# Issuing every third weight load from GpSimd's queue in an attention and LoRA-MoE layer on eight cores

## The chip, the cores and the metric

The kernel runs on all 8 cores of one Trainium2 chip. Every core takes 1024 of the 8192 rows (tokens) and all of the weights, and no core speaks to another. The metric is the device time of the slowest core, in microseconds (us).

## The reference

All arithmetic is float32. For x of 8192 x 2048, with attention over the 16 heads of one token:

```python
q = (x @ Wq.T).reshape(B, S, 16, 128)     # k and v likewise
scores = jnp.einsum('bshd,bsgd->bshg', q, k) / math.sqrt(128)
out = jnp.einsum('bshg,bsgd->bshd', softmax(scores), v).reshape(B, S, 2048)
x = layernorm(x + out @ Wo.T)
result = jnp.einsum('bsd,od->bso', x, base_w) + base_b
gate = ...                                # top 2 of 8 experts, renormalised
mid = jnp.einsum('nd,edr->ner', x, lora_A) * gate[:, :, None]
x = layernorm(x + result + 2.0 * jnp.einsum('ner,erd->nd', mid, lora_B))
```

## The kernel before

Each core works through two tiles of 512 tokens, one after the other. A tile goes through: the three products q, k and v (`stream_gemm`, L171), attention in 16 groups of 32 tokens (L345 to L458), the product wo (L480), a first layer norm (`gen_ln`, L633), the router and its gates (L646 to L702), the LoRA product (L707), the product bw with the base weights (L761) and a second layer norm that stores the output (L771).

A product streams a 2048 x 2048 weight matrix from HBM. It is cut into 64 slices of 128 x 512 floats (256 KB): four quarters of the output columns (`q`) by 16 blocks of the input (`ki`). To reach float32 accuracy with TensorE's fp32r matmuls, both sides are split into a high and a low part. For each slice:

- a DMA loads the weights into one of three raw buffers (L192);
- ScalarE casts them to the high part `whi` (L198), and VectorE subtracts it to give the low part `wlo` (L201);
- ScalarE casts the block of the input to `xsp` (L207), VectorE subtracts for its low part (L210);
- TensorE does 12 matmuls in 3 groups of 4: high by high (L233), high by low (L240), low by high (L249), into four PSUM banks.

The raw buffers are taken in turn by `wri = wcount % 3`, and `wcount` runs on through all ten products. `wri` 0 and 1 are the buffers wraw0 and wraw1; `wri` 2 is a piece of another tensor that is free just then (bufB for q, avT for k and v, bufA for wo and bw). A load waits until the low subtraction of the slice three before, the last reader of its buffer, is done. There are two `whi` and two `wlo`, so the casts run two slices ahead of TensorE at most. Each raw buffer has its own semaphore (wa, wb, wc).

The program is written once, and each engine executes its own instructions strictly in the order in which `emit` is called; waits hold up whatever is behind them on the same engine. All weight loads, the input loads and the mask are issued by SyncE (SP). GpSimd (POOL) does nothing but DMAs:

- the router's weights and bias, rwT and rb2 (L461, L466), which wait for the end of attention;
- the base bias bb and the LoRA weights laT (L636, L639), which wait for the end of the first layer norm;
- lbF (L756), which waits until TensorE has finished the LoRA product and the transposes of the gates, since it goes where laT was;
- the four stores of a tile's output (L581), each of which waits for its normalisation (L573).

Of the kernel before, what the change touches and what calls it, by code (L numbers as in the profile page):

```python
# [23 lines left out]
def build_nc(shard_t, tile_t):  # L24
# [23 lines left out]
    with contextlib.ExitStack() as ctx:  # L48
# [82 lines left out]
        def program(eng_name, E):  # L131
# [6 lines left out]
            def emit(engine, fn, waits=(), inc=None, by=1):  # L138
                if inc is not None:
                    cnt[inc] += by  # L140
                if engine == eng_name and E is not None:
                    for s, v in waits:
                        if v > 0:
                            E.wait_ge(sem[s], v)
                    r = fn(E)
                    if inc is not None:
                        r.then_inc(sem[inc], by)
                return cnt[inc] if inc is not None else None
# [22 lines left out]
            def stream_gemm(wsrc, rhs_of_kc, evac, rhs_wait=(), bias_first=None,  # L171
# [4 lines left out]
                for q in range(4):  # L176
                    oc0 = q * 4
                    banks = [(q % 2) * 4 + j for j in range(4)]
                    last_bank = {}
                    for ki in range(KC):  # L180
                        kc = ki
                        wbi = (q * KC + ki) % 2
                        wri = wcount[0] % 3
                        wcount[0] += 1
                        wr_ap = wrawB[wri][:] if wri < 2 else w2ap
# [3 lines left out]
                        if wri == 2 and not s2_used[0]:  # L189
                            dw += list(w2wait)  # L190
                            s2_used[0] = True
                        emit("sync", lambda e, kc=kc, oc0=oc0, wr_ap=wr_ap:  # L192
                             e.dma_start(out=wr_ap,
                                         in_=wsrc(kc, oc0, 4)),
                             waits=dw, inc=wsem, by=16)
# [98 lines left out]
            for tile in range(n_tiles):  # L294
# [15 lines left out]
                def mk_evac(dstbuf, guard=None):  # L310
                    first = [True]

                    def ev(e, oc, ps):
# [7 lines left out]
                     waits=[("lx", x_ld), ("ld", consts_ld)])  # L321
                xw = [("lx", x_ld)]
                stream_gemm(w_slice(d_wq), xrhs, mk_evac(bufA, bufA_guard),
                            rhs_wait=xw, w2ap=bufB[:, 0:512],
                            w2wait=([("pe", cnt["pe"])] if tile else []))
                stream_gemm(w_slice(d_wk), xrhs, mk_evac(bufB, bufB_guard),
                            rhs_wait=xw, w2ap=avT[:, 0:512],
                            w2wait=([("st", cnt["st"]), ("su", cnt["su"])]
                                    if tile else []))
                qk_dv = cnt["dv"]  # L330

                stream_gemm(w_slice(d_wv), xrhs, mk_evac(bufC, bufC_guard),
                            rhs_wait=xw, w2ap=avT[:, 0:512])
                v_dv = cnt["dv"]
# [513 lines left out]
```

How the kernel before makes its waits and increments, by code:

```python
            def emit(engine, fn, waits=(), inc=None, by=1):  # L138
                if inc is not None:
                    cnt[inc] += by
                if engine == eng_name and E is not None:
                    for s, v in waits:
                        if v > 0:
                            E.wait_ge(sem[s], v)
                    r = fn(E)
                    if inc is not None:
                        r.then_inc(sem[inc], by)
                return cnt[inc] if inc is not None else None
```

## Time and profile before

| | us |
|---|---|
| two runs | 2440.0, 2478.54 |
| their median | 2459.27 |
| the profiled execution | 2438.29 |
| its span, slowest core | 2436.5 |
| spans of the eight cores | 2428.3 to 2436.5 |
| TensorE busy | 2189.4 (90%) |
| VectorE busy | 1195.8 (49%) |
| ScalarE busy | 854.8 (35%) |
| DMA, mean rate | 78 GB/s |

Busy time is from the first to the last moment of instructions on the engine. Matmuls are pipelined, so that busy TensorE is not TensorE at its peak. Instructions that issue DMAs do not count as busy. "From issue to landing" is the time from a DMA's issue until its semaphore shows it done.

### The profile page before, as it was taken

To read this page: it belongs to the slowest core of one execution; us is meant where nothing else is said; L and a number is where in the kernel's file an instruction comes from. 1 tells how busy PE (TensorE), PEld (TensorE's weight loads), DVE (VectorE), ACT (ScalarE), POOL (GpSimd) and SP (SyncE) were. 2 spreads that over 40 slices of the span, in tenths; PEclk is the share of its full clock that TensorE was granted. 3 is DMA by queue.
4 is the path that set the end of the run, shared out by engine and by line. 5 is a ranking of instruction groups with operands and counts; after the bars stand their busy time and mean duration, and the time that the engine had idled before them with its cause. 6 is when DMAs were issued, how large, how long until landed. Compare 5 with 4: busy or idle time off the path is not lost.

```text
span 2436.5 us, 33346 instructions; the slowest of 8 cores (2428.3 to 2436.5 us)
## 1 busy us (share of the span) xinstructions
PE 2189.4 (90%) x9040; PEld 1591.5 (65%) x9040; DVE 1195.8 (49%) x2144; ACT 854.8 (35%) x1568; POOL 12.6 (1%) x22
## 2 busy tenths in 40 slices
PE   5998999999899986999789999989998999779995
PEld 4666666666776663666566666666667776536664
DVE  2444444455564455444445544454446545544444
ACT  2333333333343332233333333333334433313333
POOL 0000000000000000000000000000000000000000
PEclk9999999999999997999889999999999999889997
DMA  4232333232113320322442222222320222112222
GB/s 135 83 84 76 83 84 85 77 84 81 48 45 87 83 65 18 91 78 79 138 117 83 83 78 85 85 77 79 87 83 28 66 83 87 44 39 88 82 80 81
DMA packets 99601, 191.26 MB, mean 78 GB/s; under 512 B 11136, under 2 KB 11552, under 8 KB 98144
## 3 DMA queue, kind: packets, MB, share of 16 engines
q1 hardware_dynamic: 97216, 176.40, 25.0%
q0 software_dynamic: 2208, 12.73, 1.6%
q8 instruction: 83, 1.36, 0.2%
q14 instruction: 94, 0.77, 0.1%
HBM read 180.70 MB, written 8.39 MB: 78 GB/s over the span
## 4 chain that ended last, share of the span: by engine, by line
PE 84%; DVE 6%; issue 5%; ACT 2%; DMA 1%; SPq 0%; DVEq 0%; ACTq 0%; POOL 0%; POOLq 0%
PE pb L233 30%; PE pb L240 23%; PE pb L249 23%; DVE xsp L210 1%; PE pb L709 1%; PE pb L509 1%; PE pb L650 1%; PE pb L356 1%; PE pb L406 1%; PE pb L747 1%; PE pb L597 1%; PE pb L390 1%; ACT pb L538 1%; DVE wlo L201 1%; DVE bufC L314 1%
## 5 line engine op out<-in xcount | busy, mean ns | idle before, releaser
L233 PE MATMUL pb<-xsp,whi 128*128 128x512 f32 x2560 | 754.1, 416 | 134.9 <-DVE xsp L210 80.1
L233 PEld LDWEIGHTS pb<-xsp,whi 128*128 128x128 f32 x2560 | 435.5, 189 | 441.3 <-issue 383.6
L240 PE MATMUL pb<-xsp,whi 128*128 128x512 f32 x2560 | 695.6, 394 | 0.0
L249 PE MATMUL pb<-xsp,wlo 128*128 128x512 f32 x2560 | 688.5, 391 | 0.0
L198 ACT CAST whi<-wraw 128x512 fp32r<-128x512 f32 x427 | 266.0, 623 | 877.9 <-PE pb L249 856.6
L240 PEld LDWEIGHTS pb<-xsp,whi 128*128 128x128 f32 x2560 | 485.1, 189 | 111.2
L249 PEld LDWEIGHTS pb<-xsp,wlo 128*128 128x128 f32 x2560 | 483.1, 189 | 106.0
L201 DVE TENSOR_TENSOR wlo<-wraw,whi 128x512 fp32r<-128x512 f32 x427 | 295.1, 691 | 406.7 <-PE pb L233 335.2
L210 DVE TENSOR_TENSOR xsp<-xTs,xsp 128x512 fp32r<-128x512 f32 x384 | 265.6, 692 | 281.3 <-PE pb L240 268.1
L207 ACT CAST xsp<-xTs 128x512 fp32r<-128x512 f32 x384 | 236.9, 617 | 0.0
L210 DVE TENSOR_TENSOR xsp<-bufB,xsp 128x512 fp32r<-128x512 f32 x128 | 88.6, 692 | 104.5 <-PE pb L240 93.1
L210 DVE TENSOR_TENSOR xsp<-avT,xsp 128x512 fp32r<-128x512 f32 x128 | 88.6, 692 | 93.1 <-PE pb L240 88.3
L198 ACT CAST whi<-bufA 128x512 fp32r<-128x512 f32 x85 | 53.0, 623 | 182.9 <-PE pb L249 172.2
L198 ACT CAST whi<-avT 128x512 fp32r<-128x512 f32 x85 | 53.0, 623 | 174.7 <-PE pb L249 174.7
L201 DVE TENSOR_TENSOR wlo<-bufA,whi 128x512 fp32r<-128x512 f32 x85 | 58.8, 692 | 79.5 <-PE pb L233 67.9
L201 DVE TENSOR_TENSOR wlo<-avT,whi 128x512 fp32r<-128x512 f32 x85 | 58.7, 691 | 72.6 <-PE pb L233 66.0
L207 ACT CAST xsp<-avT 128x512 fp32r<-128x512 f32 x128 | 79.1, 618 | 3.6 <-DVE avT L431 3.6
L207 ACT CAST xsp<-bufB 128x512 fp32r<-128x512 f32 x128 | 79.0, 617 | 0.0
L198 ACT CAST whi<-bufB 128x512 fp32r<-128x512 f32 x43 | 26.8, 623 | 90.0 <-PE pb L249 86.9
L538 ACT ACTIVATE pb<-SH 128x512 f32<-128x512 f32 x48 | 28.9, 603 | 80.7 <-DVE SH L516 76.3
L509 PE MATMUL pb<-i128s,bufC 128*128 128x128 f32 x128 | 25.8, 364 | 29.7 <-DVE avT L516 13.9
L597 PE MATMUL pb<-i128s,SH 128*128 128x128 f32 x128 | 26.7, 377 | 27.2 <-DVE bufB L604 26.8
(98 smaller groups left out, 914.9 us busy)
## 6 DMA issues: line engine op xcount, KB each, us to landing
wraw<-wkT SPq DMA_DIRECT2D x86, 256.0 KB, 3.0
wraw<-bwT SPq DMA_DIRECT2D x86, 256.0 KB, 2.7
wraw<-wqT SPq DMA_DIRECT2D x85, 256.0 KB, 3.2
wraw<-wvT SPq DMA_DIRECT2D x85, 256.0 KB, 3.0
wraw<-woT SPq DMA_DIRECT2D x85, 256.0 KB, 2.8
bufB<-wqT SPq DMA_DIRECT2D x43, 256.0 KB, 3.2
avT<-wvT SPq DMA_DIRECT2D x43, 256.0 KB, 2.9
bufA<-woT SPq DMA_DIRECT2D x43, 256.0 KB, 2.7
```

What stands on the lines that cost most here:

```text
L198: e.copy(out=whiB[wbi][:].bitcast(F32R), in_=wr_ap),
L201: e.tensor_sub(wloB[wbi][:].bitcast(F32R), wr_ap, whiB[wbi][:].bitcast(F32R)),
L207: e.copy(out=xhiB[wbi].bitcast(F32R), in_=rhs_of_kc(kc)),
L210: e.tensor_sub(xloB[wbi].bitcast(F32R), rhs_of_kc(kc), xhiB[wbi].bitcast(F32R)),
L233: e.matmul(pb[b][0:128, 0:T], whiB[wbi][:].bitcast(F32R)[:, j * 128:(j + 1) * 128], xhiB[wbi].bitcast(F32R), start=st, stop=False),
L240: e.matmul(pb[b][0:128, 0:T], whiB[wbi][:].bitcast(F32R)[:, j * 128:(j + 1) * 128], xloB[wbi].bitcast(F32R), start=False, stop=False),
L249: e.matmul(pb[b][0:128, 0:T], wloB[wbi][:].bitcast(F32R)[:, j * 128:(j + 1) * 128], xhiB[wbi].bitcast(F32R), start=False, stop=sp),
L314: return e.tensor_copy(dstbuf[:].rearrange("p (t h) -> p t h", h=NH)[:, :, oc], ps)
L356: e.matmul(pb[pbS[i]][0:128, j * 128:(j + 1) * 128], bufA[:, c0:c0 + 128], bufB[:, c0:c0 + 128], start=(j == 0), stop=(j == 3)),
L509: e.matmul(pb[bnk][0:128, (kc % 4) * 128:(kc % 4) * 128 + 128], src[:, kc * T + c * 128: kc * T + c * 128 + 128], i128[:], is_transpose=Tr ...
L538: e.activation(out=pb[sqb][0:128, 0:512], in_=xt[:, q4 * 512:(q4 + 1) * 512], func=AF.Square, accum_out=s2q[si][:, q4:q4 + 1]),
L597: e.matmul(pb[bnk][0:128, (kc % 4) * 128:(kc % 4) * 128 + 128], xt[:, kc * 128:(kc + 1) * 128], i128[:], is_transpose=True, start=(kc % 4 ...
```

## The change

Loads into wraw1 are issued by GpSimd instead of SyncE. The buffer, its semaphore, its wait and the place in the program text stay the same. One line is added, so that what was line 193 and below has a number one higher.

```diff
                         if wri == 2 and not s2_used[0]:
                             dw += list(w2wait)
                             s2_used[0] = True
-                        emit("sync", lambda e, kc=kc, oc0=oc0, wr_ap=wr_ap:
+                        dq = "gpsimd" if wri == 1 else "sync"
+                        emit(dq, lambda e, kc=kc, oc0=oc0, wr_ap=wr_ap:
                              e.dma_start(out=wr_ap,
                                          in_=wsrc(kc, oc0, 4)),
                              waits=dw, inc=wsem, by=16)
```

On GpSimd, from the end of attention in the first tile to the stores of that tile, this is the row before (cb is the tile that holds rwT, ARENA holds rb2, SH holds bb, laT, lbF and the first two output blocks):

```order
L461 DMA cb<-rwT 128x16x8 [waits dv,pe,se]
L466 DMA ARENA<-rb 8x1
L636 DMA SH<-bb 128x16 [waits dv,pe]
L639 DMA SH<-laT 128x16x128 [waits pe,dv]
L756 DMA SH<-lbF 128x2048 [waits pe]
L581 DMA out<-SH 128x2048 [waits dv] x2
L581 DMA out<-avT 128x2048 [waits dv] x2
```

And this is the same stretch of GpSimd in the changed kernel, with the v product ahead of it and the q product of the second tile behind:

```order
L194 DMA wraw<-wvT 128x512 [waits dv] x21
L462 DMA cb<-rwT 128x16x8 [waits dv,pe,se]
L467 DMA ARENA<-rb 8x1
L194 DMA wraw<-woT 128x512 [waits dv] x21
L637 DMA SH<-bb 128x16 [waits dv,pe]
L640 DMA SH<-laT 128x16x128 [waits pe,dv]
L757 DMA SH<-lbF 128x2048 [waits pe]
L194 DMA wraw<-bwT 128x512 [waits dv] x22
L582 DMA out<-SH 128x2048 [waits dv] x2
L582 DMA out<-avT 128x2048 [waits dv] x2
L194 DMA wraw<-wqT 128x512 [waits dv] x21
```

The first wraw1 loads of wo now stand behind rwT and rb2, those of bw behind lbF, and those of the next tile's q behind the four stores.

At the start of the program SyncE's queue was this before:

```order
L158 DMA i128s<-id 128x128
L158 DMA i8s<-id 8x8
L301 DMA xTs<-xT 128x512 x16
L193 DMA wraw<-wqT 128x512 x2
L193 DMA bufB<-wqT 128x512
L193 DMA wraw<-wqT 128x512 [waits dv] x2
L193 DMA bufB<-wqT 128x512 [waits dv]
```

In the changed kernel it is this:

```order
L158 DMA i128s<-id 128x128
L158 DMA i8s<-id 8x8
L302 DMA xTs<-xT 128x512 x16
L194 DMA wraw<-wqT 128x512
L194 DMA bufB<-wqT 128x512
L194 DMA wraw<-wqT 128x512 [waits dv]
L194 DMA bufB<-wqT 128x512 [waits dv]
```

Of each pair of loads into wraw0 and wraw1 the second is gone; it is GpSimd's first DMA now, and has no wait.

## Rows read from the trace of the kernel before

**Rows 1.** The page: the chain that ended last, by engine.

```profile
PE 84%; DVE 6%; issue 5%; ACT 2%; DMA 1%; SPq 0%; DVEq 0%; ACTq 0%; POOL 0%; POOLq 0%
```

**Rows 2.** Timeline, k product, 300 to 316: start, us, engine, line, tiles, [idle before].

```profile
300.07 0.69 DVE L201 TENSOR_TENSOR wlo<-avT,whi 128x512 fp32r<-128x512 f32 x1 [1.00 <-PE pb L233]
...
300.86 0.33 SPq L193 DMA_DIRECT2D avT<-wkT  x1
...
301.40 0.69 DVE L210 TENSOR_TENSOR xsp<-xTs,xsp 128x512 fp32r<-128x512 f32 x1 [0.64 <-PE pb L240]
...
302.24 1.16 PE L233 MATMUL pb<-xsp,whi 128*128 128x512 f32 x4
...
305.27 1.16 PE L233 MATMUL pb<-xsp,whi 128*128 128x512 f32 x4
...
308.36 0.63 ACT L198 CAST whi<-avT 128x512 fp32r<-128x512 f32 x1 [1.89 <-PE pb L249]
```

**Rows 3.** DMAs, us from issue to landing: all of L193, then GpSimd's by window.

```profile
DMA to landing us min/median/max: 2.4/2.8/9.6
...
ARENA<-rb POOLq DMA_DIRECT2D x1, 0.0 KB, 5.4
...
SH<-laT POOLq DMA_DIRECT2D x1, 1024.0 KB, 8.4
...
SH<-lbF POOLq DMA_DIRECT2D x1, 1024.0 KB, 6.2
```

**Rows 4.** Windows (last column GB/s) and timeline, from 0 to 21 us.

```profile
0.00:20.40 20.40, 0.00 (x0) 0.00 (x0) 0.10 (x2) 0.02 (x1) 0.20 (x4) 1.00 0.82 244
...
20.38 1.28 ACT L198 ACT_TABLE_LOAD   x1 [20.38 <-DMA wraw<-wqT]
```

**Rows 5.** Timeline: GpSimd's DMAs, and the normalisation ahead of one.

```profile
698.97 1.31 POOL L461 DMA_DIRECT2D cb<-rwT  x1 [698.27 <-ACT xsp L207]
700.27 0.52 POOL L466 DMA_DIRECT2D ARENA<-rb  x1
...
985.93 0.55 POOL L756 DMA_DIRECT2D SH<-lbF  x1 [35.62 <-PE pb L233]
...
1225.30 1.35 DVE L573 TENSOR_SCALAR avT<-avT,muvb,rstdb 128x2048 f32<-128x2048 f32 x1
1227.20 0.53 POOL L581 DMA_DIRECT2D out<-avT  x1 [6.83 <-DVE avT L573]
...
1904.40 0.51 POOL L466 DMA_DIRECT2D ARENA<-rb  x1
...
2188.67 0.55 POOL L756 DMA_DIRECT2D SH<-lbF  x1 [34.93 <-PE pb L233]
```

**Rows 6.** Timeline at the starts of wo and bw, both tiles.

```profile
699.17 0.69 DVE L210 TENSOR_TENSOR xsp<-avT,xsp 128x512 fp32r<-128x512 f32 x1 [0.40 <-ACT xsp L207]
...
704.78 1.16 PE L233 MATMUL pb<-xsp,whi 128*128 128x512 f32 x4
...
985.13 1.18 PE L233 MATMUL pb<-xsp,whi 128*128 128x512 f32 x4
...
1909.46 0.62 ACT L198 CAST whi<-wraw 128x512 fp32r<-128x512 f32 x1 [5.14 <-PE pb L249]
...
2190.90 1.16 PE L233 MATMUL pb<-xsp,whi 128*128 128x512 f32 x4
```

**Rows 7.** Timeline at two restarts of TensorE: k in tile 0, q in tile 1.

```profile
230.97 2.04 PE L233 MATMUL pb<-xsp,whi 128*128 128x512 f32 x4 [4.78 <-DVE wlo L201]
...
1228.04 0.62 ACT L198 CAST whi<-bufB 128x512 fp32r<-128x512 f32 x1 [3.08 <-DMA bufB<-wqT]
...
1230.69 2.05 PE L233 MATMUL pb<-xsp,whi 128*128 128x512 f32 x4 [8.71 <-ACT xsp L207]
...
1235.88 1.09 PE L233 MATMUL pb<-xsp,whi 128*128 128x512 f32 x4
1236.14 0.62 ACT L198 CAST whi<-wraw 128x512 fp32r<-128x512 f32 x1 [5.92 <-PE pb L249]
```

## The prediction

> **What bounds the kernel now.** I read the page first, then its chain of waits, then stretches of the timeline: first the steady part of a matrix product, then each place where the GpSimd queue already has work. The span of the slowest core is 2436.5 us inside an execution of 2438.29 us (both in the table of times). The chain is 84% TensorE [rows 1]; vector work is 6% and DMA 1%. So a change of queue for a weight load matters only where it makes TensorE wait.
>
> In the steady stretch [rows 2] one slice is twelve matmuls and lasts 3.03 us (302.24 to 305.27). The subtraction that is the last reader of a weight buffer starts at 300.07 and ends at 300.76; SyncE issues the next load into that buffer at 300.86, and the cast that needs it starts at 308.36. So a load has 7.5 us from issue to need, and the loads on SyncE land in 2.8 us by the median [rows 3]. About 4.7 us of cover is left over. The weights are not late in the steady part, so there is nothing there for a second queue to win. Another thing is tight: the subtraction for the low half of the input, L210, ends at 302.09, only 0.15 us before the next slice starts [rows 2].
>
> The only load that TensorE's path waits for at any length is the very first (20.38 us, [rows 4]), with 244 GB/s flowing, mostly input tiles.
>
> **What the change does.** The slices are numbered through all ten products: 2 tiles x 5 products x 64 = 640. Those whose number leaves 1 on division by 3 use wraw1, 213 of them; their loads go from SyncE's queue to GpSimd's, in place. Nothing is added or dropped: 213 x 256 KB change queue. On SyncE the others keep their order and their waits. On GpSimd each new load stands behind whatever was emitted there before it, and those instructions have long waits. Which slice of a product is wraw1's first follows from 64 leaving 1 on division by 3: tile 0, slices 1, 0, 2, 1, 0 for q, k, v, wo, bw; tile 1, slices 2, 1, 0, 2, 1.
>
> **Steady part: 0 us.** GpSimd starts a DMA some 0.55 us after what it waited for: the normalisation ends at 1225.30 + 1.35 = 1226.65, the store is issued at 1227.20 [rows 5]. SyncE needs 0.1. So 7.0 us are left of the 7.5. No 256 KB load on this queue is in the trace. From below SyncE's 2.8 us stands, from above GpSimd's slowest, 8.4 us for a 1 MB load in 512-byte rows; the 1 MB load in 8 KB rows took 6.2 us [rows 3]. With a quarter of the bytes of either, a load should take less than 6.2, so I take it as hidden, with 1 to 3 us to spare. What is hidden costs nothing; if the cover went, each of 213 loads would cost what it is late.
>
> The Trainium skill has a rule against such a move (page "SBUF — State Buffer", section "Who interferes with whom"): a VectorE instruction in a two-port mode locks GpSimd out of the port through which it writes DMA descriptors. The trace has one instruction at double rate, L573, with 2048 elements in 1.35 us [rows 5] against 512 in 0.69 for L210 [rows 2]; it is in the layer norms, and no new load is issued during one. By the rule the sum would therefore stay as it is. The same section says that VectorE with two SBUF inputs contends with GpSimd only when the latter reads SBUF; L201 and L210 have two. That is the rival "tight subtraction" below, and the trace has one row for it: L210 at 699.17 took 0.69 us [rows 6] while GpSimd was issuing a DMA from 698.97 to 700.27, the time it always takes.
>
> **Restarts.** Two prices occur in all of the places below. From the start of the high cast to the first matmul of its slice: 1228.04 to 1230.69, 2.65 us, with 0.05 for the semaphore 2.7 [rows 7]. And the clock: after an idle of 8.71 us a slice took 1230.69 to 1235.88, 5.19 instead of 3.03, its first four matmuls 2.05 us; after one of 4.78 us, behind a long full-rate run, the first four also took 2.04 [rows 7], where 1.17 is usual [rows 2]. So a new idle of over 4 us costs another 2.2. The queue is served in order: the tiny rb2 load, issued after the router's, still took 5.4 us [rows 3]. So I land a wraw1 load 1.0 us after the DMA ahead of it (256 KB at the 244 GB/s of [rows 4] is 1.07; a faster stretch would give less).
>
> **bw product, tile 0.** wraw1 is slice 0. Before, its load was issued during the wo product and cast long ahead, and TensorE went on at 985.13 without a gap [rows 6]. Now it stands behind bb, laT and lbF; lbF waits for TensorE to finish the LoRA products and is issued at 985.93 [rows 5], landing 6.2 later at 992.1; wraw1 lands at 993.1, the product starts at 995.8. That is 10.7 late, with the clock 12.9 us. From below (2.8 us after its own issue at 986.5, no clock term) 6.9; from above (8.4 us) 12.5 + 2.2 = 14.7.
>
> **bw product, tile 1.** Slice 1. lbF is issued at 2188.67 [rows 5]; wraw1 lands at 2195.9, slice 1 starts at 2198.6 instead of 2190.90 [rows 6]: 7.7, with the clock 9.9 us. From below 2189.2 + 2.8 + 2.7 = 2194.7, 3.8; from above 9.4 + 2.2 = 11.6.
>
> **wo product, tile 0.** Slice 1, behind the router's load and rb2, which wait for the end of attention. rb2 is issued at 700.27 [rows 5] and lands at 705.7, wraw1 at 706.7; slice 1 starts at 709.4 instead of 704.78 [rows 6]: 4.6, and as that idle is about as long as the 4.78 of [rows 7], with the clock 6.8 us. From below 700.8 + 2.8 + 2.7 = 706.3, 1.5; from above 7.1 + 2.2 = 9.3.
>
> **wo product, tile 1.** Slice 2. rb2 is issued at 1904.40 [rows 5]; wraw1 lands at 1910.8, while its cast began at 1909.46 [rows 6]. 1.3 late, part of which the distance from cast to matmul takes up: 1.0 us; from 0 to 3.8 + 2.2 = 6.0.
>
> **q product, tile 1.** Slice 2, behind the four output stores, the last issued at 1227.20 [rows 5]. At 6.2 + 1.0 it lands at 1234.4; its cast starts at 1236.14 [rows 7]. Hidden by 1.7 us: 0, from -1 (slice 0's load has one fewer beside it) to 0.
>
> **Start.** GpSimd's first load has no wait and moves among the input loads, ahead of wraw0, which the first cast waits for [rows 4]: 256 KB more at 244 GB/s, 1.0 us, from 0 to 1.1.
>
> The k and v products follow a product without any other GpSimd DMA between: 0. The stores and loads that were on GpSimd before stand behind weight loads that are issued well before: 0. SyncE gets 213 fewer DMAs, and nothing waited for its issue: 0.
>
> **Sum.** 12.9 + 9.9 + 6.8 + 1.0 + 0 + 1.0 = 31.6, from 12 (6.9 + 3.8 + 1.5 + 0 - 1 + 0 = 11.2) to 43 (14.7 + 11.6 + 9.3 + 6.0 + 0 + 1.1 = 42.7). The profiled execution took 2438.29; with 31.6 it is 2469.9, about 2470, or 1.3% more, and 2450 to 2481 by the bounds. The median shown, 2459.27, is the mean of 2440.0 and 2478.54; the profile stands by the first, and I count from it. 2% of 2438 is 48.8 us, about what a measurement of this kernel can tell from no change, so the forecast is slower but within 2%.
>
> **Rivals.**
> Slow queue. Landing in the steady part takes more than 7.0 us on GpSimd, and every third slice waits. It decides from 7.0 us on: at 8.4 us, 213 x 1.4 = 298 us, some 2770 with the placements; at 7.3 us 64 us, some 2535. For it: 8.4 and 6.2 us in [rows 3]. Against it: those moved four times the bytes. Chance 0.05.
> Tight subtraction, the one on the other side of 2%. A new load is issued 0.55 us after L201 ends, just when L210 runs; L210 has 0.15 us to spare [rows 2]. If issuing a DMA holds VectorE for its 0.55 us, 213 x 0.4 = 85 us come on top: 2470 + 85 = 2555. It decides from a delay of 0.15 us, and of 0.23 us for the verdict. For it: the coincidence falls on 213 slices. Against it: the row at 699.17 [rows 6]. Chance 0.06.
> Covered anyway. The loads behind lbF and rb2 land almost beside them, the clock doesn't fall, and the loss is 12 us or less: about 2448. For it: the 2.8 us of SyncE. Against it: 5.4 us for a load of a few bytes. Chance 0.08.
> Freed SyncE. Taking a third of its DMAs away makes the rest land sooner, as the first load (20.38) or the one before 1228.04 waits for that. Worth at most a few us, about 2436; over 2% is excluded by the chain's 1% of DMA [rows 1]. The Trainium skill ("DMA: Bandwidth & Descriptors", "Issuing engines are not separate dma queues") says in the same sense that several issuing engines save only sequencer time. Chance 0.01.
>
> **How the numbers follow.** Forecast 0.80, of it 0.02 over 2%; slow queue 0.05, tight subtraction 0.06, covered 0.08, freed 0.01. Slower by over 2%: 0.05 + 0.06 + 0.02 = 0.13; faster by over 2%: 0.01 for the unforeseen; within 0.86. The range takes the forecast's 2450 to 2481 and reaches some way toward the covered case and the two slow ones: 2447 to 2495.
>
> **What the profile after would show.** GpSimd has 213 more DMAs that land in 3 to 6 us. Slices keep 3.03 us and L210 0.69. ACT waits for DMA at bw slice 0 of tile 0 and slice 1 of tile 1 for some 8 to 10 us from lbF's issue to the cast, and at wo slice 1 of tile 0 for under 5 us; each time the following four matmuls take about 2.05 us. I am wrong if slices in mid-product last over 3.1 us, if GpSimd's landings pass 7 us, or if the bw product of tile 0 starts within 6 us of lbF's issue.

## The result, and the profile after

The changed kernel took 2467.96 us by the median of nine runs (2465.3 to 2552.87), the kernel before 2440.2 us by the median of eight on the same chip. The ratio is 1.0114 [1.0101, 1.0128]: slower by 1.1%, inside the 2% that were called "no change", where the forecast was 2470 us. Runs in which some cores were granted a lower clock make the long upper ends of the ranges; they are left out of the ratios, and such cores out of the stage times, here and below.

The profiled execution took 2468.71 us, 30.4 more than the one before. Its page begins so (the chain's line answers to [rows 1]; then one group and the loads into wraw from either queue):

```profile
span 2467.2 us, 33346 instructions; the slowest of 8 cores (2453.5 to 2467.2 us)
...
q1 hardware_dynamic: 66544, 120.55, 16.1%
q0 software_dynamic: 19248, 68.58, 9.0%
...
PE 83%; DVE 6%; issue 5%; ACT 2%; DMA 1%; SPq 0%; DVEq 0%; ACTq 0%; POOL 0%; POOLq 0%
...
L211 DVE TENSOR_TENSOR xsp<-xTs,xsp 128x512 fp32r<-128x512 f32 x384 | 265.7, 692 | 281.8 <-PE pb L241 268.4
...
wraw<-wkT POOLq DMA_DIRECT2D x43, 256.0 KB, 3.2
wraw<-wkT SPq DMA_DIRECT2D x43, 256.0 KB, 2.8
...
wraw<-wvT POOLq DMA_DIRECT2D x43, 256.0 KB, 3.4
```

68.6 MB now go through GpSimd's queue (q0; 12.7 before), and its 256 KB loads of k and v land after 3.2 and 3.4 us by the median on this core, where SyncE's into wraw took 2.8 for k. The chain hardly differs from [rows 1], and the groups don't either: 1% of time is not seen there. It is seen when the start of each stage is compared, core by core. The means over the eight cores of the profiled executions:

| from ... to ... | before | after | more |
|---|---|---|---|
| span's start to the first matmul | 23.56 | 25.64 | 2.1 |
| q, k, v and attention, tile 0 | 676.02 | 676.82 | 0.8 |
| wo, tile 0 (to the layer norm's transposes) | 219.30 | 221.83 | 2.5 |
| layer norm, router, LoRA, bw, tile 0 | 285.52 | 297.41 | 11.9 |
| second norm of tile 0; q, k, v and attention, tile 1 | 697.91 | 697.11 | -0.8 |
| wo, tile 1 | 217.76 | 217.88 | 0.1 |
| layer norm to bw, tile 1 | 285.89 | 293.19 | 7.3 |
| second norm of tile 1 and the last store | 27.84 | 30.32 | 2.5 |

The sum is 26.4 us for the mean core. (The slowest core is another one in the two executions, so the spans differ by 30.7.) Between executions a stage that nothing was done to moves by up to 1.5 us: in e4 below, where no load moves, the stage of bw in tile 0 took 284.00 us. Terms under that are read from single rows and not from this table. Nearly all of it lies at the stages that the forecast named. In mid-product nothing has changed; this is the timeline of core 7 after, in the k product, to be laid beside [rows 2]:

```profile
304.86 1.16 PE L234 MATMUL pb<-xsp,whi 128*128 128x512 f32 x4
...
307.88 1.16 PE L234 MATMUL pb<-xsp,whi 128*128 128x512 f32 x4
...
309.98 0.54 POOL L194 DMA_DIRECT2D wraw<-wkT  x1 [8.55 <-DVE wlo L202]
310.08 0.69 DVE L211 TENSOR_TENSOR xsp<-xTs,xsp 128x512 fp32r<-128x512 f32 x1 [0.66 <-PE pb L241]
310.92 1.17 PE L234 MATMUL pb<-xsp,whi 128*128 128x512 f32 x4
```

A slice lasts 3.02 and 3.04 us, also the one in which GpSimd issues its load. The subtraction L211 runs beside that issue (310.08 against 309.98) and takes the usual 0.69 us; over all 384 the mean is 692 ns (the page above). This is the rival "tight subtraction", refuted in one view. The same timeline at the starts of wo (703 to 711) and bw (993 to 1008) of tile 0, its last slice (1206 to 1209), and bw of tile 1 (2208 to 2222):

```profile
702.90 0.52 POOL L467 DMA_DIRECT2D ARENA<-rb  x1
...
703.41 0.55 POOL L194 DMA_DIRECT2D wraw<-woT  x1
...
708.45 0.62 ACT L199 CAST whi<-wraw 128x512 fp32r<-128x512 f32 x1 [6.64 <-DMA wraw<-woT]
...
710.68 2.04 PE L234 MATMUL pb<-xsp,whi 128*128 128x512 f32 x4 [2.96 <-ACT xsp L208]
...
993.18 0.55 POOL L757 DMA_DIRECT2D SH<-lbF  x1 [32.92 <-PE pb L722]
993.72 0.54 POOL L194 DMA_DIRECT2D wraw<-bwT  x1
1000.42 0.62 ACT L199 CAST whi<-wraw 128x512 fp32r<-128x512 f32 x1 [22.02 <-DMA wraw<-bwT]
...
1003.08 2.04 PE L234 MATMUL pb<-xsp,whi 128*128 128x512 f32 x4 [10.46 <-ACT xsp L208]
...
1007.77 1.17 PE L234 MATMUL pb<-xsp,whi 128*128 128x512 f32 x4
...
1206.60 0.62 ACT L199 CAST whi<-wraw 128x512 fp32r<-128x512 f32 x1 [4.03 <-PE pb L241]
...
1208.84 1.15 PE L234 MATMUL pb<-xsp,whi 128*128 128x512 f32 x4 [1.46 <-DVE xsp L211]
...
2208.71 0.55 POOL L757 DMA_DIRECT2D SH<-lbF  x1 [33.18 <-PE pb L234]
...
2209.25 0.54 POOL L194 DMA_DIRECT2D wraw<-bwT  x1
...
2214.66 0.62 ACT L199 CAST whi<-wraw 128x512 fp32r<-128x512 f32 x1 [20.34 <-DMA wraw<-bwT]
...
2216.89 2.05 PE L234 MATMUL pb<-xsp,whi 128*128 128x512 f32 x4 [5.60 <-ACT xsp L208]
...
2222.03 1.09 PE L234 MATMUL pb<-xsp,whi 128*128 128x512 f32 x4
```

Read each as a relay. A DMA of the old kind is issued late, because it waits for a stage to end; the weight load is issued 0.51 to 0.54 us later, though its buffer has been free for long; the cast waits for its landing, and TensorE for the cast. Before, TensorE went on at the second and the fourth place without a gap [rows 6]; now it stands for 10.46 and 5.60 us, and the slice behind the gap takes 4.69 and 5.14 us instead of 3.03, since the clock has fallen. The granted clock is the third number from the end in these windows of the same core, behind the gaps at wo and bw (0.50 is 1.2 GHz; in mid-product, from 302 to 314, it is 1.00, which is 2.4 GHz):

```profile
710.68:715.90 5.22, 5.22 (x12) 4.09 (x13) 1.15 (x2) 0.00 (x0) 0.35 (x1) 0.50 0.42 100
1003.08:1007.77 4.69, 4.69 (x12) 3.42 (x13) 0.72 (x2) 0.00 (x0) 0.00 (x0) 0.61 0.48 115
```

In the waits of this core the two places are one line. Its 42.4 us are the 22.02 and 20.34 for which ScalarE stood idle before the two casts, and most of that cost nothing; the 10.46 and 5.60 in TensorE's rows are what counts:

```profile
ACT whi L199 <- DMA wraw<-bwT: 42.4, 2, 22.0
```

The row at 1208.84 was not foreseen. It is the last slice of bw in tile 0.

### The profile page after: what moved, and what is told of

The parts are those of the page before. It is cut to its first block, busy times and chain, and to the rows that moved or that the text cites. A ratio compares the mean times of both kernels' runs of the same rounds, so it can differ in the third digit from the quotient of the medians.

```text
span 2467.2 us, 33346 instructions; the slowest of 8 cores (2453.5 to 2467.2 us)
## 1 busy us (share of the span) xinstructions
PE 2198.0 (89%) x9040; PEld 1598.5 (65%) x9040; DVE 1195.9 (48%) x2144; ACT 855.0 (35%) x1568; POOL 127.0 (5%) x235
## 2 busy tenths in 40 slices
DMA packets 85970, 191.27 MB, mean 78 GB/s; under 512 B 11136, under 2 KB 11552, under 8 KB 84512
## 4 chain that ended last, share of the span: by engine, by line
PE 83%; DVE 6%; issue 5%; ACT 2%; DMA 1%; SPq 0%; DVEq 0%; ACTq 0%; POOL 0%; POOLq 0%
PE pb L234 29%; PE pb L241 23%; PE pb L250 22%; DVE xsp L211 1%; PE pb L710 1%; PE pb L510 1%; PE pb L651 1%; PE pb L407 1%; PE pb L357 1%; PE pb L748 1%; PE pb L598 1%; PE pb L391 1%; DVE wlo L202 1%; ACT pb L539 1%; ACT xsp L208 1%
## 5 line engine op out<-in xcount | busy, mean ns | idle before, releaser
L234 PE MATMUL pb<-xsp,whi 128*128 128x512 f32 x2560 | 757.3, 418 | 156.6 <-DVE xsp L211 86.4
L234 PEld LDWEIGHTS pb<-xsp,whi 128*128 128x128 f32 x2560 | 437.9, 190 | 463.3 <-issue 404.4
L199 ACT CAST whi<-wraw 128x512 fp32r<-128x512 f32 x427 | 266.0, 623 | 926.1 <-PE pb L250 846.3
L211 DVE TENSOR_TENSOR xsp<-xTs,xsp 128x512 fp32r<-128x512 f32 x384 | 265.7, 692 | 281.8 <-PE pb L241 268.4
L211 DVE TENSOR_TENSOR xsp<-avT,xsp 128x512 fp32r<-128x512 f32 x128 | 88.6, 692 | 92.1 <-PE pb L241 87.3
L211 DVE TENSOR_TENSOR xsp<-bufB,xsp 128x512 fp32r<-128x512 f32 x128 | 88.6, 692 | 90.9 <-PE pb L241 79.6
L199 ACT CAST whi<-avT 128x512 fp32r<-128x512 f32 x85 | 52.9, 623 | 174.6 <-PE pb L250 174.6
L199 ACT CAST whi<-bufA 128x512 fp32r<-128x512 f32 x85 | 52.9, 623 | 162.0 <-PE pb L250 151.4
L199 ACT CAST whi<-bufB 128x512 fp32r<-128x512 f32 x43 | 26.8, 623 | 90.0 <-PE pb L250 87.6
```

The source lines that it names most:

```text
L199: e.copy(out=whiB[wbi][:].bitcast(F32R), in_=wr_ap),
L211: e.tensor_sub(xloB[wbi].bitcast(F32R), rhs_of_kc(kc), xhiB[wbi].bitcast(F32R)),
L234: e.matmul(pb[b][0:128, 0:T], whiB[wbi][:].bitcast(F32R)[:, j * 128:(j + 1) * 128], xhiB[wbi].bitcast(F32R), start=st, stop=False),
```

## The experiments

In all of them loads issued by GpSimd have semaphores of their own beside wa, wb and wc, which moves no instruction. In the kernels e1, e2, e6 and e10 this and a flag add lines: what is L199, L211 and L234 in the changed kernel is L205, L217 and L240 there; its L234 is L236 in e5 and L237 in e7. "End" is the time from the issue of the last store to the end of the span, since the last row of the table above turned out to be in it: 6.0 us on all cores before, 8.5 to 8.6 after.

**The four first loads alone, and all but them.** For e1_first_on_sync (with `w1_first=True` for wo and bw; `n1` counts a product's loads into wraw1):

```diff
+                        n1[0] += (wri == 1)
                         dq = "gpsimd" if wri == 1 else "sync"
+                        if w1_first and n1[0] == 1:
+                            dq = "sync"
```

> The changed kernel, but the first wraw1 load of each wo and each bw product (four loads) is issued by SyncE again; the other 209 stay on GpSimd. Placement theory: the 22 us that the traces show at the starts of wo and bw (2.5, 11.9, 0.1 and 7.3 by the mean of the cores) go, and what is left is the start (2.1) and the end after the last store (2.5): 4 to 5 us over the kernel before, some 2445. Steady theory (every load from GpSimd costs a little): most of the 28 us stays, 2460 or more. In the trace no idle of TensorE at wo slice 1 and bw slices 0 and 1; from the last store's issue to the end of the span 8.5 us if the number of GpSimd's DMAs sets it.

For e2_only_first:

```diff
-                        dq = "gpsimd" if wri == 1 else "sync"
+                        n1[0] += (wri == 1)
+                        dq = "sync"
+                        if w1_first and wri == 1 and n1[0] == 1:
+                            dq = "gpsimd"
```

> The reverse: only these four loads are issued by GpSimd, all others by SyncE. Placement theory: 22 us over the kernel before, some 2462, with TensorE idle for about 10 us before bw slice 0 of tile 0. Steady theory: under 5 us over the kernel before, some 2442. If the number of GpSimd's DMAs sets the time from the last store to the end, it is 6.0 us here as before, and 8.5 if it is something else in the program.

With 209 loads on GpSimd, e1 gave 1.0048 [1.0010, 1.0087]; with four, e2 gave 1.0114 [1.0058, 1.0169], as much as the change, but the interval is wide. The stages say it more closely. Six cores of each profile can be read (in e1 all but 4 and 5, in e2 all but 2 and 3). Against the same cores before, e2 is 19 us longer: 2.4 at wo and 10.5 at bw in tile 0, 5.8 at bw in tile 1, 0.8 at the end. In e2 the first matmul is at 23.5 us as before, and bw of tile 0 starts as late as in the changed kernel, by 9.0 to 10.2 us. Timeline of e2, core 0:

```profile
987.52 0.55 POOL L763 DMA_DIRECT2D SH<-lbF  x1 [34.58 <-PE pb L728]
988.06 0.54 POOL L200 DMA_DIRECT2D wraw<-bwT  x1
994.52 0.62 ACT L205 CAST whi<-wraw 128x512 fp32r<-128x512 f32 x1 [21.80 <-DMA wraw<-bwT]
...
997.20 2.05 PE L240 MATMUL pb<-xsp,whi 128*128 128x512 f32 x4 [10.24 <-DVE wlo L208]
```

So 19 of the change's 26.4 us come from four loads of 213, and most of the loss is not one of amount but of place. In e1 the six cores have spans of 2434.2 to 2440.2, first matmuls at 24.5 to 26.5, and an end of 8.4. They are 4.3 us longer than before, 2.0 of it before the first matmul and 2.4 at the end: what remains in e1 is the start and the end.

**More loads, where nothing stands ahead of them.** All 256 loads of k and v from GpSimd, the rest from SyncE:

```diff
-                        dq = "gpsimd" if wri == 1 else "sync"
+                        dq = "gpsimd" if gq else "sync"
```

> All 256 loads of the k and v products come from GpSimd, one every 3.03 us instead of every 9.1, and all others from SyncE. No GpSimd DMA stands ahead of them with a wait. Placement theory: no cost in k and v, slices of 3.03 us, landings of 3 to 4 us; only the time from last store to end may grow, to 9 us if it goes by the number of DMAs: 2440 to 2444. Slow-queue or tight-subtraction theory: a delay of 0.1 us or more on each of 256 slices, 2465 or more.

The result is 1.0004 [0.9956, 1.0053], with 43 more loads on GpSimd than the change has. The page of e3:

```profile
wraw<-wkT POOLq DMA_DIRECT2D x86, 256.0 KB, 2.9
...
wraw<-wvT POOLq DMA_DIRECT2D x85, 256.0 KB, 3.0
avT<-wvT POOLq DMA_DIRECT2D x43, 256.0 KB, 3.0
```

When all loads of a product are GpSimd's, they land in 2.9 to 3.0 us on this core (2.9 to 3.4 by the median of each of the eight). From k's first slice to v's last the cores take 408.7 us in the mean, 408.4 before and 408.6 in the changed kernel. A GpSimd load costs nothing that can be seen in mid-product, with or without company on the other queue.

**The start.** Only the program's first load into wraw1:

```diff
-                        dq = "gpsimd" if wri == 1 else "sync"
+                        dq = "gpsimd" if wcount[0] == 2 else "sync"
```

> One single load, the first wraw1 load of the program, is issued by GpSimd, so that it runs among the input loads. If the start term (I put it at 1.0 us, the traces of the two kernels differ by 2.1 in the mean of the cores) comes from this load: the first matmul starts at 25.6 instead of 23.6 us, and the total is 2 us over the kernel before, 2442. If the 2.1 us were scatter between runs: 23.6 and 2440.

In the total nothing can be told: 0.9989 [0.9957, 1.002]. The profile shows it: the first matmul is at 25.5 us in the mean against 23.56 before and 25.64 after. Core 0 of e5:

```profile
21.98 1.28 ACT L201 ACT_TABLE_LOAD   x1 [21.98 <-DMA wraw<-wqT]
...
25.43 2.05 PE L236 MATMUL pb<-xsp,whi 128*128 128x512 f32 x4 [25.43 <-DVE xsp L213]
```

One load ahead of the input costs 2.0 us there. How is to be seen in SyncE's queue. The first line is core 0 of the kernel before, the second core 0 of e5:

```profile
1.94 8.72 SPq L301 DMA_DIRECT2D xTs<-xT  x16
1.91 11.07 SPq L304 DMA_DIRECT2D xTs<-xT  x16
```

The 16 input loads are issued as early, but it takes SyncE 2.3 us longer to issue them while GpSimd's load is under way, and wraw0's load stands behind them.

**Is the longer end a matter of instructions?** The kernel before, with a GpSimd instruction that does nothing in the place, and with the waits, of each of the 213 loads:

```diff
+                        if wri == 1:
+                            emit("gpsimd", lambda e: e.nop(), waits=dw)
```

> The kernel before with one more GpSimd instruction at each wraw1 slice, a no-operation that waits as the moved load does; the loads stay on SyncE. It asks where the 2.5 us after the last store come from (from the last store's issue to the end of the span: 6.0 before, 8.5 in the changed kernel, 8.4 with 209 loads on GpSimd, 6.7 with 256 that end after the v product of tile 1, 6.8 with four). If the length of GpSimd's instruction stream sets it: 8.5. If its DMAs do: 6.0. The rest as before, 2440 (first matmul at 23.6, no new idle).

2436.72 us in one run, beside 2436.3 for the kernel before, end 6.0 (6.3 on one core). Neither the number of instructions nor the waits on GpSimd lengthen it. And with bw of tile 1 back on SyncE (`wcount[0] <= 576` as a further condition for GpSimd), 192 loads staying:

> The changed kernel, but all wraw1 loads of the last product (bw of tile 1) come from SyncE; 192 stay on GpSimd. Placement theory: the 7.3 us at that product go and the others stay, first matmul at 25.6, 9.6 us of idle before bw slice 0 of tile 0: 2458 or, if the end falls back to 6.7 us too, 2457. If the time after the last store goes by the number of DMAs it stays near 8.4; if by how late GpSimd is still loading, it falls to 6.0 to 6.9.

One run took 2454.14, 3 us under the forecast. Transposes of the last norm stand at 2419.97 (mean) against 2429.88 after; the end is 6.8 to 7.1. That takes away both the queue at 2208 and most of what the end had gained.

**The reverse, bw of tile 1 alone,** without its first load, 20 loads:

```diff
-                        dq = "gpsimd" if wri == 1 else "sync"
+                        dq = "gpsimd" if wri == 1 and wcount[0] > 580 else "sync"
```

> Only the wraw1 loads of the last product (bw of tile 1), without its first, come from GpSimd: 20 loads, all others from SyncE. It asks again for the time from the last store's issue to the end of the span. If loads in the last product set it: 8.4 us. If the number of GpSimd's DMAs does: 6.1 to 6.9. Everything else as before: 2438 to 2441, no idle at bw slice 1.

Of three runs (2439.28, 2583.15, 2601.38) the first counts; the kernel before took 2436.31 beside it. The stages are as before, and the end is 7.6 to 7.9 us. The last store is a good place to read the end. Each pair of lines is that store and the last DRAIN of GpSimd, an instruction that closes the program (L48 of the trace); first after, core 7, then before, core 1. The DRAIN's numbers are its duration in ns (min, median, max) and its start:

```profile
2458.62 0.53 POOL L582 DMA_DIRECT2D out<-avT  x1 [6.83 <-DVE avT L574]
L48 POOLq DRAIN  x1: 4066/4066/4066, 2462.9 to 2462.9; - x1
```

```profile
2430.51 0.53 POOL L581 DMA_DIRECT2D out<-avT  x1 [6.70 <-DVE avT L573]
L48 POOLq DRAIN  x1: 1534/1534/1534, 2434.8 to 2434.8; - x1
```

In both, the DRAIN starts 4.3 us after the store's issue, so the store is as fast. What is longer is the DRAIN itself, 4.07 us against 1.53, and that is the whole 2.5 us. The DMA engines move nothing beside it (0 GB/s from 2463.0 to 2467.2 after and from 2435.0 to 2436.5 before). All kernels together; the DRAIN is the same on all cores to 0.01 us, but for e2:

| kernel | loads on GpSimd | of them in the last product | end, us | DRAIN, us |
|---|---|---|---|---|
| before, e4, e7 | 0 | 0 | 6.0 to 6.3 | 1.53 |
| e5 | 1 | 0 | 6.1 to 6.2 | 1.62 |
| e2 | 4 | 1 | 6.8 to 7.0 | 1.92 to 1.96 |
| e3 | 256 | 0 | 6.7 to 6.9 | 2.19 |
| e8 | 192 | 0 | 6.8 to 7.1 | 2.35 |
| e9 | 20 | 20 | 7.6 to 7.9 | 3.17 |
| e10 | 203 | 19 | 8.2 to 8.4 | 3.74 |
| e6, e1 | 207, 209 | 20 | 8.4 to 8.5 | 3.90 |
| after | 213 | 21 | 8.5 to 8.6 | 4.07 |

The DRAIN grows with loads that GpSimd issues, but not with their number alone. Each load of the last product adds 0.082 us: e9's 20 add 1.63, and the 21 by which the changed kernel differs from e8 add 1.72. The one load of e5, the program's first, adds 0.08 too. But the 192 of e8 and the 256 of e3 together add only 0.81 and 0.65. Which loads count, and what GpSimd does in that time, stays open.

**All exceptions.** The change with its six bad loads back on SyncE: the first of the program, the first of each wo and bw, and the last of bw in tile 0.

```diff
                         dq = "gpsimd" if wri == 1 else "sync"
+                        if (w1_first and n1[0] == 1) or wcount[0] in (2, 320):
+                            dq = "sync"
```

> The changed kernel with six loads given back to SyncE: the program's first wraw1 load, the first of wo and bw in both tiles, and the last of bw in tile 0, which in the changed kernel is issued after the 4 MB of the next input have been put in SyncE's queue. 207 stay on GpSimd. Placement theory: nothing but the 2.4 us after the last store remains, 2442 or 2443, first matmul at 23.6, no wait of ScalarE for a bw load. Steady theory: 2450 or more.

1.0025 [1.0007, 1.0043]: near, but more than the end alone. In bw of tile 0 TensorE stood for slice 3 on all eight cores, 1.5 to 3.4 us, 2.4 in the mean. Timeline of e6, core 6:

```profile
985.01 0.56 POOL L763 DMA_DIRECT2D SH<-lbF  x1 [34.88 <-PE pb L256]
...
985.82 0.54 POOL L200 DMA_DIRECT2D wraw<-bwT  x1 [0.25 <-issue]
...
992.86 0.62 ACT L205 CAST whi<-wraw 128x512 fp32r<-128x512 f32 x1 [6.03 <-DMA wraw<-bwT]
...
995.09 2.05 PE L240 MATMUL pb<-xsp,whi 128*128 128x512 f32 x4 [3.44 <-ACT xsp L214]
```

With the first load mended, the second one into wraw1 follows lbF by 0.8 us and is late in its turn. In the changed kernel the wait for the first had hidden it. The next kernel moves this one back as well, at both wo and bw:

```diff
-                        if (w1_first and n1[0] == 1) or wcount[0] in (2, 320):
+                        if (w1_first and n1[0] <= 2) or wcount[0] in (2, 320):
```

> e6_all_exceptions left 4 to 5 us, not 2.4: in five of its cores ScalarE waited 4 to 6 us for the load of bw slice 3 in tile 0, the second wraw1 load of that product. Its buffer is free long before, but on GpSimd it too stands behind lbF. Here the second wraw1 load of each wo and bw goes back to SyncE as well; 203 loads stay on GpSimd. If the queue behind lbF is the cause: no wait of ScalarE for a bw load in any core, and the time from the first matmul to the last store is that of the kernel before; only the 2.4 us after the last store remain: a ratio of 1.001 to the kernel before, 2439 or 2440. If the rest was a steady cost of the other 203 loads: 1.0025 as before.

1.0004 [0.9984, 1.0025]. TensorE stands for slice 3 on no core, and ScalarE waits for a bw load on one alone (slice 6, 1.97 us, at no cost to TensorE). But two cores waited at another edge, that of q in tile 1. Core 1 of e10:

```profile
1226.59 0.53 POOL L588 DMA_DIRECT2D out<-avT  x1 [6.82 <-DVE avT L580]
1227.12 0.55 POOL L200 DMA_DIRECT2D wraw<-wqT  x1
...
1234.72 0.62 ACT L205 CAST whi<-wraw 128x512 fp32r<-128x512 f32 x1 [5.20 <-DMA wraw<-wqT]
...
1236.95 1.16 PE L240 MATMUL pb<-xsp,whi 128*128 128x512 f32 x4 [1.04 <-DVE xsp L217]
```

Behind a 1 MB store the load took 7.6 us to its cast, and TensorE lost 1.04 (1.64 on core 5). The changed kernel has this wait too, 0.69 and 0.76 us on cores 2 and 5.

**The wait that was there before.** The kernel before, with all loads on SyncE, and one thing else: the input of tile 0 comes in four groups with a semaphore each (x0 to x3). The first goes ahead of the weights, the others behind weight loads 3, 6 and 9.

```diff
+                        if x_hook is not None and q == 0 and ki in (2, 5, 8):
+                            x_hook((ki + 1) // 3)
...
+                        if x_wait is not None and q == 0 and ki % 4 == 0:
+                            xw.append(x_wait(ki // 4))
```

> The kernel before, but the 16 input blocks of tile 0 are loaded in four groups with a semaphore each, and groups 1 to 3 stand in SyncE's queue behind weight loads 3, 6 and 9. Theory: the first cast waits for 1.25 MB instead of 4.25 MB in front of it; at the 244 GB/s of the first stretch that is 12 us less, the first matmul starts at 11 to 13 us instead of 23.6, and the total is 2428 to 2430. Rival: later groups or weights then come late and TensorE waits in slices 3 to 12 for what it has gained: 2436 or more.

2428.46 us (2427.08 to 2625.53, nine runs), ratio 0.9959 [0.9942, 0.9976]: it beats the kernel before, and so the changed one. Core 0 of e7, against 20.38 in [rows 4]:

```profile
10.10 1.28 ACT L200 ACT_TABLE_LOAD   x1 [10.10 <-DMA wraw<-wqT]
...
13.55 2.05 PE L237 MATMUL pb<-xsp,whi 128*128 128x512 f32 x4 [13.55 <-DVE xsp L214]
```

The cast waits 10.3 us less for wraw, the first matmul is 10.1 us earlier in the mean of the cores (13.43 against 23.56), and the total falls by 0.4%, some 10 us. What SyncE had to give was its order, not its load.

## Why the prediction was right, step by step

The mechanism was right: GpSimd's queue is in order, and loads pay where something late stands ahead of them. e2 shows it with four loads, e3 and e10 show the other side. The 31.6 us of the forecast compare with 27.8 between the medians. That they are so near is in part luck: the terms at wo and bw were 8.8 us too large together, and 3.6 us at the start and the end were not in the sum.

- **Steady part, 0.** Right. Slices 3.02 to 3.04, landings of 3.2 and 3.4 us by the median against 7.0 of room; over 7 us, a sign of being wrong that the prediction named, are only the program's first load (7.1 to 8.3 us on the cores) and the last of bw in tile 0 (7.3 to 9.3), both beside a burst of input loads. "Slow queue" is refuted by that, "tight subtraction" by L211's 692 ns, "freed SyncE" by k and v, which did not get shorter (408.4 us before, 408.6 after). "Covered anyway" fails at bw.
- **bw, tile 0, 12.9.** The step behind lbF measured 9.6 us of idle (9.0 to 10.5 on the cores), forecast 10.7, and 2.0 of clock, forecast 2.2. On core 7 the cast starts 7.24 us after lbF's issue (993.18 to 1000.42), just the 6.2 + 1.0 of the forecast; the other cores are quicker, and the term is 1.3 too large in the mean. With the 1.1 us of the last slice (below) the parts add to 12.7, and the stage grew by 11.9; the rest is within the 1.5 us by which such a stage moves.
- **bw, tile 1, 9.9.** Mis-sized by the step that lands wraw1 at 2195.9, 7.2 us after lbF's issue: here the cast starts 5.95 us after lbF's issue (2208.71 to 2214.66). That leaves 5.8 us of idle (5.4 to 6.6) in place of 7.7, and with 2.0 of clock the stage is 7.3 longer.
- **wo, tile 0, 6.8.** The term that was worst: 2.5. Even on core 7, the latest, the cast starts 5.55 us after rb2's issue (702.90 to 708.45) and not 6.4, so that the idle is 0.35 to 2.96 us, 1.5 in the mean, and on five of eight cores the clock doesn't fall (core 0's next slice: granted 1.00, core 7's 0.50). The forecast took 4.6 of idle and the 2.2 of clock with it.
- **wo, tile 1, 1.0.** 0.1; the cast waited (at 1929.82, for 5.46 us), its matmuls did not. The distance from cast to matmul took up all of it.
- **q, tile 1, 0.** Nearly right, but the margin of 1.7 us was not there on all cores: slice 2 stood 0.69 and 0.76 us on two of eight (0.2 in the mean), and e10 shows two over the edge as well.
- **Start, 1.0.** 2.1, and e5 shows that it is all this load's. It was priced by its bytes. But SyncE also issues more slowly while GpSimd's load is under way: wraw0's load is issued at 12.5 to 13.8 on the cores after (13.0 on core 0 of e5), and at 10.6 to 11.2 before. That delay is as long as the whole loss, so it is the likely cause; why SyncE is slower there was not tried.
- **"On SyncE the others keep their order": true, but wraw1's loads lost theirs.** Not in the sum: 1.1 us (0 to 1.7) in the last slice of bw, tile 0. Before, that slice's load was ahead of the 16 input loads of the next tile in SyncE's own order; now SyncE starts the 4 MB burst while GpSimd's load still waits for its buffer, and the load lands 8.4 to 9.3 us after its issue on the seven cores that stood. In e2, where the load is SyncE's, no core stands at that slice, and bw of tile 0 costs 10.5 us more than before in place of 11.9.
- **The end.** Not in the sum: 2.5 us, all of it in GpSimd's last DRAIN. The DRAIN is in the trace of before (1.53 us), but nothing there tells that it would grow.

What was called 31.6 is so 2.1 + 2.5 + 11.9 + 0.1 + 7.3 + 2.5 = 26.4, with 0.8 and -0.8 between the stages cancelling.

The Trainium skill says ("DMA: Bandwidth & Descriptors", "Issuing engines are not separate DMA queues") that issuing from several engines saves only the time of the issue. The runs agree: 1.0004 for e3, and no place where the loads on GpSimd won anything.

## What to carry to other kernels

A DMA moved to another engine's queue takes on that queue's waits: write down, for the first and the second use in every stage, what stands ahead of it there and when that is released. Write down also what the old queue's order did for it, such as keeping it ahead of a burst. Where mid-product cover is several us, as here, another queue gains nothing; the time is where TensorE waits for a first load, and there the order of the loads was worth more here (0.4% in e7) than their engine.

## What was not expected of the hardware

- The clock after short idles. In wo of tile 0 the cores had idles of 0.35 to 2.96 us at the same point, one slice after an idle of 3.06 us. With 0.67 us (core 0) the slice behind took 3.04 (706.64 to 709.68), and up to 1.59 us it stayed at 3.0 to 3.1; with 2.16 us (core 3) it took 4.56, with 2.96 us (core 7) 5.25. The granted clock was 1.00 in core 0's slice, 0.64 in core 3's and 0.50 in core 7's. In e6, at slice 3 of bw in tile 0, it is the same behind full-rate work: 1.48 to 1.64 us of idle left the slice at 3.0, 2.21 to 3.44 us made it 4.3 to 5.3. Core 3 of after:

```profile
708.02 2.04 PE L234 MATMUL pb<-xsp,whi 128*128 128x512 f32 x4 [2.16 <-ACT xsp L208]
...
712.58 1.16 PE L234 MATMUL pb<-xsp,whi 128*128 128x512 f32 x4
```

- The end of the program: GpSimd's last DRAIN takes 1.53 us without weight loads from GpSimd and up to 4.07 with them, as the table shows, with no data moving.
- Packets: the change turned 99601 DMA packets into 85970, 64 fewer for each of 213 loads of the same bytes. Neither the time of a slice nor DMA's share of the chain shows any of it.
